# Opening as one program over chunks, and the last chunk's operands moved into both attentions

**Profile.** One profiled execution on the slowest core, in us unless ns is written; L12 is line 12 of the kernel. 1 busy time (PEld: TensorE's weight loads), 2 busy tenths in 40 slices (PEclk: granted clock), 3 DMA queues, 4 the chain that ended last, 5 costly groups with the idle time before them and its releaser, 6 DMA issues. The chain is left out here.

```text
span 1060.9 us, 18131 instructions
## 1 busy us (share of the span) xinstructions
PE 928.6 (88%) x6702; PEld 468.5 (44%) x6702; DVE 703.9 (66%) x1544; ACT 583.8 (55%) x1118; POOL 219.9 (21%) x490
## 2 busy tenths in 40 slices
PE   3516999999999999789999788994799999999898
PEld 2312333333327776456777444552333333334454
DVE  4968999998524655666565384445989999841542
ACT  1232678888765675233676433333368778883332
POOL 0550233222210103310001130013022322221100
PEclk9755899999988999899999899997589999998999
DMA  4141112100002000000000101005111110000000
GB/s 101 33 127 53 33 45 93 47 3 3 2 2 110 1 1 1 1 1 1 1 1 1 46 6 25 1 1 177 48 37 43 32 33 2 3 1 1 1 21 20
DMA packets 22288, 30.70 MB, mean 29 GB/s; under 512 B 5792, under 2 KB 14368, under 8 KB 21920
## 3 DMA queue, kind: packets, MB, share of 16 engines
q1 hardware_dynamic: 22200, 29.54, 9.5%
HBM read 21.79 MB, written 7.34 MB: 27 GB/s over the span
## 5 line engine op out<-in xcount | busy, mean ns | idle before, releaser
L1385 ACT ACTIVATE probs<-score_ps 128x512 f32<-128x512 f32 (+2 forms) x640 | 312.2, 570 | 113.7 <-PE score_ps L1239 111.5
L1312 DVE TENSOR_REDUCE negmax<-side_ps 128x2 f32<-128x1024 f32 (+3 forms) x256 | 285.9, 1168 | 26.8 <-PE side_ps L1204 26.3
L1239 PE MATMUL score_ps<-q_stack,k_stack 54*128 54x512 bf16 (+3 forms) x768 | 167.7, 348 | 5.9 <-ACT probs L1385 3.3
L1262 PE MATMUL sums_ps<-probs,v_tok 128*9 128x512 f32 (+3 forms) x1536 | 163.6, 504 | 1.2 <-ACT sums L1375 1.0
L1204 PE MATMUL side_ps<-k_stack,q_stack 54*128 54x512 bf16 (+3 forms) x768 | 138.0, 367 | 8.3 <-DVE negmax L1312 7.6
L1891 DVE SCALAR_TENSOR_TENSOR x<-banks,share,x 128x128 f32<-128x128 f32 x256 | 71.9, 343 | 76.2 <-PE banks L1842 75.4
L1842 PEld LDWEIGHTS banks<-w_moe,square 128*128 128x128 f32 x768 | 100.9, 192 | 47.0 <-issue 41.7
L1423 POOL TENSOR_SCALAR_AFFINE_SELECT probs<-probs 128x512 f32<-128x512 f32 (+1 forms) x120 | 77.7, 665 | 151.9 <-ACT probs L1385 143.7
L1842 PE MATMUL banks<-w_moe,square 128*128 128x128 f32 x768 | 102.0, 276 | 0.8 <-DVE x L1891 0.5
L1827 PE MATMUL banks<-xT_first,w_moe 128*128 128x512 f32 x192 | 100.7, 610 | 0.0
L1239 PEld LDWEIGHTS score_ps<-q_stack,k_stack 54*128 54x128 bf16 x768 | 54.2, 96 | 93.1 <-ACT probs L1385 70.6
(11 more groups left out here) (266 smaller groups left out, 1250.9 us busy)
## 6 DMA issues: line engine op xcount, KB each, us to landing
parts_rot<-parts SPq DMA_DIRECT2D x4, 768.0 KB, 3.7
q_stack<-rows SPq DMA_DIRECT2D x192, 2.0 KB
parts_ali<-parts SPq DMA_DIRECT2D x4, 768.0 KB, 3.8
w_pair<-w_pair SPq DMA_DIRECT2D x1, 2561.0 KB, 8.9
w_moe<-w_moe SPq DMA_DIRECT2D x1, 1540.0 KB, 6.6
q_stack<-parts_rot SPq DMA_DIRECT2D x16, 96.0 KB
k_stack<-parts_rot SPq DMA_DIRECT2D x16, 96.0 KB
q_stack<-parts_ali SPq DMA_DIRECT2D x16, 96.0 KB
```

The costliest lines, as they stand in the source:

```text
L1239: last = pe.matmul(score_slot(m)[:, at:at + b - a], k_stack[own(s), first + kt * P:first + (kt + 1) * P], q_stack[own(s), first + a:first ...
L1262: last = pe.matmul(sums_ps[j * SLOT:j * SLOT + DH + 1, a - half * CW:b - half * CW], v_tok[:, g * GROUP + j, kt, :], probs[:, (g * N + i) ...
L1312: last = dve.tensor_reduce(negmax[:, :, pair, first:first + step * (len(segments) - 1) + 1:step], bank[:, :, 0:len(segments) * n_keys * P] ...
L1385: act.activation(probs[:, u % PROBS_RING, j, 0:w], score_slot(m)[:, 0:w], ACT.Exp).then_inc(exp_done.sem, 1)
```

**Timings so far.**

| what | value |
|---|---|
| median of 3 runs | 1063.35 us (1061.42 to 1063.64) |
| profiled execution | 1062.65 us, span 1060.9 us |
| PE, DVE, ACT, POOL busy | 928.6, 703.9, 583.8, 219.9 us |
| load of x, issue to landing | 6.5 us |
| statistics of 16 tiles on DVE (L231, L236) | 3.19 + 1.17 us |
| scaling of 16 tiles on DVE (L243) | 4.19 us |
| four transposes of keys on PE (L415) | 1.12 us |
| one subtraction of 128 x 512 on POOL (L603) | 1.15 us |
| last normalisation of keys on DVE (L498) | 67.92 us, lasts 0.69 us |
| first split of maxima on POOL (L1441) | 87.91 us |

**Computes.**

```python
x = x + rotary_attention(_layernorm(x), Wq, Wkv, Wo, bo, ln_g, ln_b)      # first
x = x + experts(_layernorm(x), ...)
x = x + wide_attention(_layernorm(x), ...)
x = x + experts(_layernorm(x), ...)
x = x + recurrence(_layernorm(x), ...)
x = x + lora_experts(_layernorm(x), ...)
x = x + slope_attention(_layernorm(x), w_attn, w_proj)                    # seventh
x = x + lora_experts(_layernorm(x), ...)

def _layernorm(x, axis=-1, eps=1e-05):
    return (x - mean(x)) / sqrt(var(x) + eps)

# rotary_attention, the part in front of the scores
q, kv = split_heads(x @ Wq.T), split_heads(x @ Wkv.T)
q = q * cos + rotate_half(q) * sin
kv = kv * cos + rotate_half(kv) * sin
q = q * DH ** -0.5
lkv = layernorm(kv, ln_g, ln_b)      # over the 8 numbers of a head; keys and values
```

**Change tried.** The first three blocks become one (`stage_opening`). x comes in four loads, one for each chunk; statistics, roots (now on POOL by a power, not on ACT and DVE), scaling, transposes and copies run by chunk between the projections. The opening makes the parts of the first three chunks and ends with the fourth normalised; its transposes, copies, subtractions and store become a `RotaryTail` that runs inside the attention: on PE ahead of the fourth item of its order, on ACT, POOL and SP ahead of their work (on SP behind the loads of groups 1 and 2). The buffers of the parts lie in five of the eight slots of the probabilities, and ACT waits for the store and the values before its first exponential. Before the second attention, the bf16 middle and low parts of the last chunk and its store move into the attention in the same way (`PlainTail`, two slots), and VectorE takes the remainder of chunk 1 ahead of the last scaling.

```diff
...
+class Opening:
...
+    def stats(self, dve, c):
+        dve.wait_ge(self.landed[c].sem, self.landed[c].at(16))
+        for t in self.tiles(c):
+            last = dve.bn_stats(self.own[:, t, :], self.core.x[:, t, :])
...
+    def root(self, pool, c):
...
+        pool.tensor_tensor(rstd, shifted, self.core.minus_half[:, 0:CHUNK], ALU.pow).then_inc(self.step.sem, 1)
...
+class RotaryTail:
+    SLOTS = 5
...
+    def turn(self, pe, banks):
+        for i, rows in enumerate((self.rotated[:, 1, 0, :, :], self.k_tok[:, 1, :, :])):
+            for j in range(CHUNK):
+                last = pe.transpose(banks[:, i, j * P:(j + 1) * P], rows[:, j, :], self.core.ident)
+        last.then_inc(self.turned.sem, 1)
...
+    def copies(self, act, banks):
+        act.wait_ge(self.turned.sem, self.turned.at(1))
+        q, k = banks[:, 0, :], banks[:, 1, :]
+        act.mul(self.full[:, 1, 0, :], q, self.scale)
+        act.mul(self.part(0, 0), q, self.scale).then_inc(self.high_ready.sem, 1)
+        for out in (self.full[:, 1, 1, :], self.part(1, 0)):
+            last = act.activation(out, k, ACT.Identity, bias=self.gain_shift[:, 1:2], scale=self.gain_shift[:, 0:1])
+        last.then_inc(self.high_ready.sem, 1)
+        for i in range(2):
+            act.wait_ge(self.rest_ready.sem, self.rest_ready.at(i + 1))
+            act.copy(self.part(i, 1), self.rest[:, i, :]).then_inc(self.middle_ready.sem, 1)
+
+    def rests(self, pool):
...
+
+    def store(self, sp):
+        sp.wait_ge(self.high_ready.sem, self.high_ready.at(2))
+        sp.wait_ge(self.low_ready.sem, self.low_ready.at(2))
+        sp.dma_start(self.stacks.parts[:, :, (CHUNKS - 1) * CW:CHUNKS * CW].rearrange("a p n -> p a n"),
+                     self.parts[:, 1, :, :]).then_inc(self.stored.sem, 16)
...
+def stage_opening(core, x_view, const_in, w_in, masks_in, fixed_rows, xT, weights, scale, stacks, v_tok, tail):
+    TURNED = CHUNKS - 1
...
+            pe.wait_ge(const_landed.sem, const_landed.at(16))
+            norm.turn(pe, turned_ps, 0)
+            pe.wait_ge(weights_landed.sem, weights_landed.at(16))
             project(0)
+            norm.turn(pe, turned_ps, 1)
             project(1)
+            for c in (2, 3):
+                norm.turn(pe, turned_ps, c)
...
+            norm.stats(dve, 0)
+            norm.stats(dve, 1)
+            norm.scale(dve, 0)
+            norm.stats(dve, 2)
+            norm.scale(dve, 1)
+            norm.stats(dve, 3)
+            norm.scale(dve, 2)
+            dve.wait_ge(const_landed.sem, const_landed.at(16))
             multiply(0)
+            norm.scale(dve, 3)
             mean_of(0)
             center(0)
...
-                else:
+                elif c < TURNED:
                     rest_of(c - 1)
...
-            rest_of(CHUNKS - 1)
+            rest_of(CHUNKS - 2)
...
+            norm.load(sp, x_view, 0)
+            sp.dma_start(core.const[:, :], const_in).then_inc(const_landed.sem, 16)
+            norm.load(sp, x_view, 1)
+            sp.dma_start(weights[:, :], w_in).then_inc(weights_landed.sem, 16)
+            for c in (2, 3):
+                norm.load(sp, x_view, c)
...
-        probs = sb("probs", [P, PROBS_RING, GROUP, CW])
+        probs = sb("probs", [P, PROBS_RING - LENT, GROUP, CW])
...
+            for n, item in enumerate(PE_ORDER):
+                if n == TAIL_TURN:
+                    tail.turn(pe, score_ps)
...
+            tail.copies(act, score_ps)
             for s in stored:
                 act.wait_ge(s.sem, s.at(0))
+            tail.wait_stored(act)
...
+            tail.rests(pool)
             for item in POOL_ORDER:
...
             load(1)
             load(2)
+            tail.store(sp)
...
-            operands.rest_of(dve, 0)
+            for c in (0, 1):
+                operands.rest_of(dve, c)
             second.scale(dve, LAST)
-            for c in range(1, CHUNKS):
+            for c in (2, LAST):
                 operands.rest_of(dve, c)
...
-            for c in range(CHUNKS):
+            for c in range(LAST):
                 operands.low_of(pool, c)
```

More of the change, by code:

```diff
@@ L136, in mask_halves @@
     return [(field(t, MASKS, "ident"), field(t, MASKS, name)) for t in (core.masks, core.masks_swapped)]
[L139 to L162, removed]
@@ L165 @@
-ROOT_STEPS = 5
[L168 to L183, removed]
@@ new lines, with __init__, tiles, load @@
+ROOT_STEPS = 5
+class Opening:
+    def __init__(self, core, ctx, xT):
+        self.core, self.xT = core, xT
+        self.landed = [core.counted(f"open_x_landed_{c}", 16) for c in range(CHUNKS)]
+        self.set = core.counted("open_constants_set", 1)
+        self.stats_ready = core.counted("open_stats_ready", CHUNKS)
+        self.moments_ready = core.counted("open_moments_ready", CHUNKS)
+        self.step = core.counted("open_root_step", 5 * CHUNKS)
+        self.rooted = core.counted("open_rooted", CHUNKS)
+        self.normed_ready = core.counted("open_normed_ready", CHUNKS)
+        self.turned = core.counted("open_turned", CHUNKS)
+        self.xT_ready = core.counted("open_xT_ready", CHUNKS)
+        self.own = core.sbuf(ctx, "open_stats", [P, TILES, 6])
+        self.moments = core.sbuf(ctx, "open_moments", [P, TILES, 2])
+        self.shifted, self.spare, self.rstd = (core.sbuf(ctx, name, [P, TILES])
+                                               for name in ("open_shifted", "open_spare", "open_rstd"))
+        self.normed = core.sbuf(ctx, "open_normed", [P, TILES, P])
+    def tiles(self, c):
+        return range(CHUNK * c, CHUNK * (c + 1))
+    def load(self, sp, source, c):
+        own = slice(CHUNK * c, CHUNK * (c + 1))
+        sp.dma_start(self.core.x[:, own, :], source[:, own, :]).then_inc(self.landed[c].sem, 16)
+    def constants(self, dve):
+        dve.memset(self.core.twos[:, :], 2.0)
+        dve.memset(self.core.minus_half[:, :], -0.5).then_inc(self.set.sem, 1)
+    def stats(self, dve, c):
+        dve.wait_ge(self.landed[c].sem, self.landed[c].at(16))
+        for t in self.tiles(c):
+            last = dve.bn_stats(self.own[:, t, :], self.core.x[:, t, :])
+        last.then_inc(self.stats_ready.sem, 1)
+        dve.wait_ge(self.stats_ready.sem, self.stats_ready.at(c + 1))
+        for t in self.tiles(c):
+            last = dve.bn_aggr(self.moments[:, t, :], self.own[:, t, :])
+        last.then_inc(self.moments_ready.sem, 1)
+    def root(self, pool, c):
+        own = slice(CHUNK * c, CHUNK * (c + 1))
+        shifted, spare, rstd = self.shifted[:, own], self.spare[:, own], self.rstd[:, own]
+        n = 5 * c
+        if c == 0:
+            pool.wait_ge(self.set.sem, self.set.at(1))
+        pool.wait_ge(self.moments_ready.sem, self.moments_ready.at(c + 1))
+        pool.tensor_scalar(shifted, self.moments[:, own, 1], 1.0, 1e-5, ALU.mult, ALU.add).then_inc(self.step.sem, 1)
+        pool.wait_ge(self.step.sem, self.step.at(n + 1))
+        pool.tensor_tensor(rstd, shifted, self.core.minus_half[:, 0:CHUNK], ALU.pow).then_inc(self.step.sem, 1)
+        pool.wait_ge(self.step.sem, self.step.at(n + 2))
+        pool.tensor_tensor(spare, rstd, rstd, ALU.mult).then_inc(self.step.sem, 1)
+        pool.wait_ge(self.step.sem, self.step.at(n + 3))
+        pool.tensor_tensor(spare, spare, shifted, ALU.mult).then_inc(self.step.sem, 1)
+        pool.wait_ge(self.step.sem, self.step.at(n + 4))
+        pool.tensor_scalar(spare, spare, -0.5, 1.5, ALU.mult, ALU.add).then_inc(self.step.sem, 1)
+        pool.wait_ge(self.step.sem, self.step.at(n + 5))
+        pool.tensor_tensor(rstd, rstd, spare, ALU.mult).then_inc(self.rooted.sem, 1)
+    def scale(self, dve, c):
+        dve.wait_ge(self.moments_ready.sem, self.moments_ready.at(c + 1))
+        dve.wait_ge(self.rooted.sem, self.rooted.at(c + 1))
+        for t in self.tiles(c):
+            last = dve.tensor_scalar(self.normed[:, t, :], self.core.x[:, t, :], self.moments[:, t, 0:1],
+                                     self.rstd[:, t:t + 1], ALU.subtract, ALU.mult)
+        last.then_inc(self.normed_ready.sem, 1)
+    def turn(self, pe, banks, c):
+        pe.wait_ge(self.normed_ready.sem, self.normed_ready.at(c + 1))
+        if c >= 2:
+            pe.wait_ge(self.xT_ready.sem, self.xT_ready.at(c - 1))
+        for j, t in enumerate(self.tiles(c)):
+            last = pe.transpose(banks[:, 0, c % 2, j * P:(j + 1) * P], self.normed[:, t, :], self.core.ident)
+        last.then_inc(self.turned.sem, 1)
+    def copy(self, act, banks, c):
+        act.wait_ge(self.turned.sem, self.turned.at(c + 1))
+        act.copy(self.xT[:, c * CW:(c + 1) * CW], banks[:, 0, c % 2, :]).then_inc(self.xT_ready.sem, 1)
+    def wait_xT(self, pe, c):
+        pe.wait_ge(self.xT_ready.sem, self.xT_ready.at(c + 1))
@@ L324, in load_stacks, with __init__, slot, place @@
             a += n
-def stage_rotary_operands(core, xT, weights, scale, stacks, v_tok):
+class RotaryTail:
+    SLOTS = 5
+    def __init__(self, core, lent, weights, scale, stacks, v_tok):
```

(152 more changed lines are left out.)

30 lines of the change are left out of this document (15 added, 15 removed).

**After the run.** The edit saved 1.5% of the run time.

| | before | after |
|---|---|---|
| median of 4 runs each | 1063.32 us | 1045.99 us (1044.81 to 1050.48) |
| ratio, 95% interval | | 0.9849 (0.9822 to 0.9877) |
| profiled execution, span | 1062.65 us, 1060.9 us | 1046.96 us, 1044.4 us |
| PE, DVE, ACT, POOL busy | 928.6, 703.9, 583.8, 219.9 us | 926.0, 703.4, 585.1, 229.1 us |

The kernel is faster by 17.3 us in these runs. No engine has noticeably less to do (TensorE 2.6 us, the others less); GpSimd has 9 us more. So the time did not come out of work, but out of chains of waits. The windows of the trace after, cut at the same points of the work, answer to the earlier trace rows.

The account below looks back on a forecast made before the run. The prediction took chains of waits, not full engines, to set the end where the change acts. Its terms, 10 + 4.5 - 1.5 + 1.5 = 14.5 us off 1063.35, gave 1049 us, range 1042 to 1056.

Parts of the forecast that it names:

- The end is set by chains, so time cut ahead of an attention comes off the end: Opening and later stages: each starts when the one before ends; TensorE works only 12.17 of 31.60 us in the opening.
- The opening by chunks saves about 10 us: Front of the opening: first rotation product near 13.5 us instead of 24.55, fourth scaling (1.1 us) after it; saves about 10 us.
- Moving the last chunk saves 4.5 us at the start of the attention, and the transposes give 1.5 back: Opening's last chunk moved beside the rotary attention's first maxima: saves 4.5 us; moved transposes hold those maxima up about 1.5 us.
- Ahead of the second attention the earlier remainder gains 1.5 us, and leaving the last chunk out gains little: Second attention's start at 734.48 us: earlier second remainder brings its first key load forward about 1.5 us; omitting last chunk gains little.
- The clock could put off its rise and cost 15 us: Rotary attention: clock rise 30 us later at half speed costs about 15 us, time about 1066; chance of slower 0.03.
- The sum: Whole kernel: 10 + 4.5 - 1.5 + 1.5 = 14.5 us off 1063.35, so 1049.

**Why the prediction was right, and where a term was off.**

The forecast was 1049 us (1042 to 1056); the first measurement gave 1045.99 us against 1063.32 before, and a second one 1051.44 us against 1061.60. **The main cause of the gain is the shortened chain ahead of the rotary attention**: its first split of maxima into bf16 parts came at 76.55 us instead of 87.91, 11.36 us earlier, and the work of this attention behind it is the same as before. With the opening by chunks alone that mark moved by 7.70 us (1054.66 us in all, against 1063.20 before), with the moved last chunk alone by 3.73 us (1058.27 us in all), and the two add up to 11.43.

- **"The end is set by chains, so time cut ahead of an attention comes off the end."** Right. TensorE, VectorE and ScalarE kept their busy times within 3 us, and in the first trace the marks behind that split stayed 10.8 to 12.7 us early up to the second attention.
- **"The opening by chunks saves about 10 us."** This is the term that was mis-sized: it saved 7.5 us (the first rotated keys began at 19.50 us instead of 27.01). I had put the first rotation product at 13.5 us, and it came at 15.16: the first statistics began at 3.92 us and VectorE then waited three times for GpSimd's roots, 1.8 us in all. And I had counted 1.1 us for the fourth scaling, which took 2.08: one of its four instructions took 1.316 us instead of 0.335, behind an addition of 1.32 us on GpSimd that had begun just before. With that addition held back the scaling took 1.10 us and the mark moved by another 0.94 us. The Trainium skill ("SBUF — State Buffer", section "Who interferes with whom") says that VectorE and GpSimd share a pair of ports as an exclusive lock, and that a scaling of this kind can need it; the traces agree, with 1.316 us beside the addition and at most 0.433 us with the addition held back. Not every GpSimd operation did this: two of the scalings took 1.12 us for their four instructions beside a power on GpSimd of 1.01 us.
- **"Moving the last chunk saves 4.5 us at the start of the attention, and the transposes give 1.5 back."** Right in kind, and nearly in size: with that piece alone VectorE entered the attention 4.71 us earlier, and 1.0 us was given back by the first split. The subtractions on GpSimd ended 2.22 us ahead of that split.
- **"Ahead of the second attention the earlier remainder gains 1.5 us, and leaving the last chunk out gains little."** The first load of keys did come 1.5 us earlier in its stage (13.92 us behind the first copy instead of 15.45). The gain at the start of the attention was 1.57 us in the first trace, but 0.83 us in the second (18.02 and 18.76 us for the stage, 19.59 before), where the end of the block and not the load came last. And the two edits are not independent, as the step had it. With the moved work put back and the new order kept, the stage took 21.30 us, longer than before; with the order put back and the moved work kept, 19.75 us. The new order lets the first group's loads begin earlier but makes the last chunk late, and only because that chunk's tail is moved out does the block end in time. Each alone gains nothing.
- **"The clock could put off its rise and cost 15 us."** It did not. Before, the granted clock was 0.56 in the 20.1 us after the first exponentials and 1.00 behind them; after, it was 0.58 in the 20.0 us after them, and then 1.00. The moved work put off nothing in that trace. In the second trace of the change the two stretches had 0.54 and 0.85, and the gain at the marks went from 11.44 to 9.72 us there; with the opening by chunks alone it was much the same (0.54 and 0.86, and 7.70 to 6.03 us). So a microsecond or two was lost there in some executions, not 15.
- **The sum.** The measured terms of the first trace are 7.5 + 4.86 - 1.0 + 1.57 = 12.9 us (14.5 forecast; 4.86 is 12.36 at the start of the attention less 7.5). The first measurement showed 17.3 us, the second 10.2, and the means of all executions lie 13.6 us apart (1049.02 us over 10 of the change, 1062.65 over 24 of the kernel before). That this mean falls on the forecast is partly luck: 2.5 us too much was counted for the opening and 0.5 us too much given back for the transposes, and stages that the change doesn't touch differ by several us between executions. A stretch of the LoRA experts took 43.0 us before and in the first trace of the change (granted clock 0.97 in both), 44.3 us in the second trace of the change (0.92), and 47.4 us with the order of the remainders put back (0.88). The stretch between the last split of the rotary attention and the next stage's first root on GpSimd took 79.2 us before (0.91), 80.0 us in the first trace of the change (0.89) and 75.5 us in the second (0.98). Executions of one kernel differ accordingly: the kernel before took 1059.27 to 1066.62 us, the change 1044.81 to 1052.47 us, and the variant with the moved work ahead of the second attention put back 1044.88 to 1056.33 us. So the first measurement lay further below the kernel before than its chains account for, and the second less far. The intervals of the two ratios (0.9822 to 0.9877 and 0.9882 to 0.9921) don't meet. Whether the change also shifts how often the clock falls later on is not excluded: that LoRA stretch was 1.3 to 4.4 us longer than before in six of the seven traces that hold the change or a part of it, and there is one trace of the kernel before. This stays open.

**What to carry to other kernels.**

Ask of an opening how late its first full-rate work starts, and cut the load, the statistics and the transposes into the pieces in which that work consumes them; count for it the waits between engines, not only the durations. A tail of operands that nothing needs for the first 20 us of the next stage can run inside that stage, if its buffers lie where that stage writes late; what it costs is the engine that is the bottleneck there, here 1 us of transposes ahead of the maxima. And where two edits touch one chain, undo each alone: ahead of the second attention either one by itself gained nothing, and one of them lost 1.7 us. Where executions of one kernel differ by 7 us, judge a piece of 1 or 2 us by the length of its stage in the trace, and look at more than one trace.

**What the runs showed of the hardware that was not expected.**

- One scaling of 128 x 128 on VectorE stood behind a GpSimd addition of 1.32 us for about 1 us (1.316 us instead of 0.335), while the 16 statistics, several of them beside GpSimd's roots, took 0.274 to 0.294 us each. The same delay may lie in the loop over the chunks, before and after the change: VectorE's subtraction of the mean took 0.69 us for the first chunk and 1.54 or 1.55 us for the others, which ran beside a multiplication on GpSimd of 1.06 us. No run took that multiplication away.
- TensorE's granted clock differed at one place of unchanged code from one execution to the next: 0.73 and 0.88 (with the order of the remainders put back), or 0.92 and 1.00 (with the change), in two stretches of 15 us. These are averages between its two levels of 1.2 and 2.4 GHz (0.50 and 1.00). The stage behind them began 4.2 us later (707.13 instead of 702.97 us). The Trainium skill ("TensorE: Matmul & The Clock Gate", section "What's actually happening") says that the gate's observation is not tied to the kernel's start and that a change therefore falls differently from run to run; the traces agree in that the clock differed, and no run here shows that this is why.
